# Equal rows of maxima and a tail with turned experts in a gated attention and mixture-of-experts kernel

## The edit

The row of maxima is written as 64 equal rows to partitions 0 to 63 of `qb`, against -1/64 in `kb`; the high parts move to partitions 64 to 127. In the tail, the normalised `z` is formed and transposed, experts are computed with their columns on partitions and tokens along the free dimension, in 4 tiles each of 16 columns of every expert, so that one transposed selection `b_sel`, each expert's weight repeated 16 times, gates all tiles. `rstd2` comes from GpSimd as a power of -0.5, the Sigmoid table takes the place of the Sqrt table after the last Exp, and the 10 warm-up matmuls behind the expert products go. `KT` is 4, `EJ` 16 and `KH` 2. ScalarE's work behind `zT` is the first half of `sg`, `us`, `ss`, the second half of `sg`; the copies of `hT` and `hsT` go. Of the two gating products `h` the second half comes first, behind `gated`, and the first half waits for `a_pool`. Cut to its core:

```diff
-    WARMUPS, WARMUPS_END, WARMUPS_ROUTE, WARM_ROWS = 14, 4, 10, 16
+    WARMUPS, WARMUPS_END, WARM_ROWS = 14, 4, 16
+    KT, EJ = E * I // P, P // E
+    KH = KT // 2
@@ sync
-                sp.dma_start(qb[0:DH, hs, :], qa[0:DH, hs, :]).then_inc(qb_copied[i - 1], 16)
+                sp.dma_start(qb[DH:P, hs, :], qa[0:DH, hs, :]).then_inc(qb_copied[i - 1], 16)
@@ gpsimd
-            nc.gpsimd.tensor_copy(qb[0:DH, 2 * a:2 * b, :], qa[0:DH, 2 * a:2 * b, :]).then_inc(qb_ready, 1)
+            nc.gpsimd.tensor_copy(qb[DH:P, 2 * a:2 * b, :], qa[0:DH, 2 * a:2 * b, :]).then_inc(qb_ready, 1)
+            pool.wait_ge(qb_ready, 1)
...
+            pool.wait_ge(var2_ready, 1)
+            nc.gpsimd.tensor_tensor(rstd2[:, :], var2[:, :], mhalf[:, :], ALU.pow).then_inc(rstd2_ready, 1)
             pool.wait_ge(us_ready, 1)
             pool.wait_ge(sg_ready, 1)
-            nc.gpsimd.tensor_tensor(h[:, 0:EP, :], sg[:, 0:EP, :], us[:, :, :], ALU.mult).then_inc(h_ready, 1)
+            pool.wait_ge(sel_ready, 1)
+            nc.gpsimd.tensor_tensor(au[:, 0:KH, :], sg[:, 0:KH, :], us[:, :, :], ALU.mult).then_inc(a_pool, 1)
@@ tensor
             pe.wait_ge(xcT_ready, 1)
...
+            mm(b_r[:, 0:E], xcT[:, :], wgus[:, C_ROUTER:C_ROUTER + E]).then_inc(r_done, 1)
+            pe.wait_ge(z_ready, 1)
+            nc.tensor.transpose(b_z[:, 0:P], z[:, :], ident[:, :]).then_inc(zT_done, 1)
+            pe.wait_ge(zT_ready, 1)
+            def expert_products(banks, base, half):
+                for k in range(KH):
+                    c0 = base + (half * KH + k) * P
+                    last = mm(banks[half][:, k * P:(k + 1) * P], wgus[:, c0:c0 + P], zT[:, :])
+                return last
+            expert_products(b_g, 0, 0).then_inc(g_done, 1)
+            expert_products(b_u, E * I, 0).then_inc(u_done, 1)
+            mm(b_sh[:, 0:P], wgus[:, C_SHARED:C_SHARED + 2 * I], zT[:, :]).then_inc(sh_done, 1)
+            expert_products(b_g, 0, 1).then_inc(g_done, 1)
+            expert_products(b_u, E * I, 1).then_inc(u_done, 1)
+            pe.wait_ge(sel_ready, 1)
+            nc.tensor.transpose(b_sel[:, 0:P], sel[:, 0:E, :].rearrange("p e j -> p (e j)"), ident[:, :]).then_inc(sel_spread, 1)
+            pe.wait_ge(ld_d, 32)
+            pe.wait_ge(hs_ready, 1)
+            mm(b_so[:, 0:DIM], hsT[:, :], wds[:, :]).then_inc(so_done, 1)
+            for n, half in enumerate((1, 0)):
+                pe.wait_ge(h_ready, n + 1)
+                for k in range(half * KH, (half + 1) * KH):
+                    last = mm(b_d[:, 0:DIM], h[:, k, :], wd[:, k, :], start=(k == KH), stop=(k == KH - 1))
@@ scalar
-                nc.scalar.activation(qb[DH:OW, 2 * u:2 * u + 2, :], bC[0:1, 0:2 * P].rearrange("p (h q) -> p h q", h=2),
+                nc.scalar.activation(qb[0:DH, 2 * u:2 * u + 2, :], bC[0:DH, 0:2 * P].rearrange("p (h q) -> p h q", h=2),
                                      ACT.Copy).then_inc(crow_ready, 1)
...
-            nc.scalar.activation(idle[:, 0:1], eps[:, 0:1], ACT.Sqrt)
+            nc.scalar.activation(idle[:, 0:1], eps[:, 0:1], ACT.Sigmoid)
...
             nc.scalar.activation(xcT[:, :], b_xc[:, 0:P], ACT.Copy).then_inc(xcT_ready, 1)
...
+            act.wait_ge(r_done, 1)
             act.wait_ge(rstd2_ready, 1)
-            nc.scalar.activation(sc[:, :], b_s[:, 2 * I:2 * I + E], ACT.Sigmoid, scale=rstd2[:, :]).then_inc(sc_ready, 1)
+            nc.scalar.activation(sc[:, :], b_r[:, 0:E], ACT.Sigmoid, scale=rstd2[:, :]).then_inc(sc_ready, 1)
+            act.wait_ge(zT_done, 1)
+            nc.scalar.activation(zT[:, :], b_z[:, 0:P], ACT.Copy).then_inc(zT_ready, 1)
             nc.scalar.activation(idle[:, 2:3], eps[:, 0:1], ACT.Silu)
...
@@ vector
-            nc.vector.memset(kb[DH:OW, :], -1.0)
+            nc.vector.memset(kb[0:DH, :], -1.0 / DH)
...
-            nc.vector.reciprocal(rstd2[:, :], std2[:, :]).then_inc(rstd2_ready, 1)
+            nc.vector.tensor_scalar(var2[:, :], mv2[:, 1:2], EPS, None, ALU.add).then_inc(var2_ready, 1)
             dve.wait_ge(rstd2_ready, 1)
...
+            nc.vector.tensor_scalar(z[:, :], xc[:, :], rstd2[:, :], None, ALU.mult).then_inc(z_ready, 1)
...
-            chosen = mark(nc.vector.scalar_tensor_tensor(sel[:, 0:E], rank[:, :], float(TOPK), sc[:, :], ALU.is_lt, ALU.mult))
+            nc.vector.scalar_tensor_tensor(sel[:, 0:E, :], rank[:, :].unsqueeze(2).broadcast_to([P, E, EJ]), float(TOPK),
+                                           sc[:, :].unsqueeze(2).broadcast_to([P, E, EJ]), ALU.is_lt, ALU.mult).then_inc(sel_ready, 1)
+            dve.wait_ge(ss_ready, 1)
+            nc.vector.tensor_tensor(hsT[:, :], b_sh[I:2 * I, 0:P], ss[:, :], ALU.mult).then_inc(hs_ready, 1)
+            dve.wait_ge(u_done, 2)
+            dve.wait_ge(sg_ready, 2)
+            gated = mark(nc.vector.tensor_tensor(au[:, KH:KT, :], b_u[1][:, 0:KH * P].rearrange("p (k q) -> p k q", q=P),
+                                                 sg[:, KH:KT, :], ALU.mult))
+            dve.wait_ge(sel_spread, 1)
+            for half in (1, 0):
+                ks = slice(half * KH, (half + 1) * KH)
+                nc.vector.tensor_tensor(h[:, ks, :], b_sel[:, 0:P].unsqueeze(1).broadcast_to([P, KH, P]), au[:, ks, :],
+                                        ALU.mult).then_inc(h_ready, 1)
...
```

More of the change, by code:

```diff
@@ L30, in flamingo_gated_moe @@
     FF_EARLY = FT - 1
-    EP = E // 2
+    KT, EJ = E * I // P, P // E
+    KH = KT // 2
     OW = DH + 1
@@ L69, in flamingo_gated_moe @@
         b_w, b_xc = bank[3], bank[6]
-        b_g, b_u, b_s = bank[0], [bank[5], bank[1]], bank[2]
-        b_hT, b_hsT = [bank[4], bank[7]], bank[6]
-        b_so, b_d = bank[5], bank[3]
+        b_g, b_u = [bank[0], bank[2]], [bank[1], bank[3]]
+        b_r, b_sh, b_z, b_sel = bank[4], bank[5], bank[7], bank[6]
+        b_so, b_d = bank[4], bank[7]
         xs = sb("xs", [P, DIM])
@@ L81, in flamingo_gated_moe @@
         wgus = sb("wgus", [P, 2 * E * I + 2 * I + E])
-        wd = sb("wd", [P, EP, DIM])
+        wd = sb("wd", [P, KT, DIM])
         wds = sb("wds", [I, DIM])
@@ L102, in flamingo_gated_moe @@
         qa = sb("qa", [P, H, P], F16)
-        qb = sb("qb", [OW, H, P], F16)
+        qb = sb("qb", [P, H, P], F16)
         ka = sb("ka", [P, J], F16)
-        kb = sb("kb", [OW, J], F16)
+        kb = sb("kb", [P, J], F16)
         vm = sb("vm", [P, JT, VW], F16)
@@ L121, in flamingo_gated_moe @@
         x1_sum = sb("x1_sum", [P, 1])
-        stats2, mv2, std2, rstd2 = sb("stats2", [P, 6]), sb("mv2", [P, 2]), sb("std2", [P, 1]), sb("rstd2", [P, 1])
+        stats2, mv2, var2, rstd2 = sb("stats2", [P, 6]), sb("mv2", [P, 2]), sb("var2", [P, 1]), sb("rstd2", [P, 1])
+        mhalf = sb("mhalf", [P, 1])
+        z, zT = sb("z", [P, DIM]), sb("zT", [P, P])
         xc = sb("xc", [P, DIM])
@@ L127, in flamingo_gated_moe @@
         diff_g, diff = sb("diff_g", [P, NG, NG]), sb("diff", [P, E, E])
-        sel = sb("sel", [P, E + 1])
+        sel = sb("sel", [P, E + 1, EJ])
         wsum, routed_scale = sb("wsum", [P, 1]), sb("routed_scale", [P, 1])
[L130 to L134, removed]
+        sg, us, au = sb("sg", [P, KT, P]), sb("us", [P, KH, P]), sb("au", [P, KT, P])
+        h = sb("h", [P, KT, P])
+        ss, hsT = sb("ss", [I, P]), sb("hsT", [I, P])
         base = sb("base", [P, DIM])
@@ L163, in flamingo_gated_moe @@
         xc_ready, xcT_done, xcT_ready = sem("xc_ready"), sem("xcT_done"), sem("xcT_ready")
[L164 to L169, removed]
+        var2_ready, rstd2_ready, sc_ready = sem("var2_ready"), sem("rstd2_ready"), sem("sc_ready")
+        z_ready, zT_done, zT_ready = sem("z_ready"), sem("zT_done"), sem("zT_ready")
+        r_done, g_done, u_done, sh_done = sem("r_done"), sem("g_done"), sem("u_done"), sem("sh_done")
+        sg_ready, us_ready, ss_ready = sem("sg_ready"), sem("us_ready"), sem("ss_ready")
+        a_pool, sel_ready, sel_spread, h_ready = sem("a_pool"), sem("sel_ready"), sem("sel_spread"), sem("h_ready")
+        hs_ready, so_done = sem("hs_ready"), sem("so_done")
         d_done, out_ready, stored = sem("d_done"), sem("out_ready"), sem("stored")
@@ L220, in _ @@
             nc.gpsimd.memset(eps[:, 1:2], EPS * EPS).then_inc(consts, 1)
-            pool.wait_ge(consts, 8)
+            nc.gpsimd.memset(mhalf[:, :], -0.5).then_inc(consts, 1)
+            pool.wait_ge(consts, 9)
             nc.gpsimd.affine_select(out=ties[:, :, :], in_=ties[:, :, :], compare_op=ALU.is_ge, fill=-TINY, base=0,
@@ L227, in _ @@
             pool.wait_ge(qh_ready, 1)
-            nc.gpsimd.tensor_copy(qb[0:DH, 2 * a:2 * b, :], qa[0:DH, 2 * a:2 * b, :]).then_inc(qb_ready, 1)
+            pool.wait_ge(consts, 10)
+            nc.gpsimd.tensor_copy(qb[DH:P, 2 * a:2 * b, :], qa[0:DH, 2 * a:2 * b, :]).then_inc(qb_ready, 1)
+            pool.wait_ge(qb_ready, 1)
             for n in range(SPLIT):
@@ L448, in _ @@
             pe.wait_ge(xcT_ready, 1)
[L449 to L455, removed]
@@ L458, in _ @@
```

(64 more changed lines are left out.)

## The computation

```python
# xattn: xn = LN(layernorm(x)); cn = LN(ctx)
q = heads(xn @ Wq) * 64 ** -0.5          # 16 heads of 64
k, v = split(cn @ Wkv)                   # one k, v for all heads, 512 rows
out = softmax(q @ k.T) @ v @ Wo + (silu(gate) * h) @ Wff2     # gate, h from xn @ Wff1
x = x + tanh(g_xattn) * out
# ffn, on n = layernorm(x), without gain
s = sigmoid(n @ gate_w.T)                # 8 experts, 4 groups of 2
# with the bias added: best 2 groups, of them the best 4 experts; weights s/sum(s) * 2.5
routed = sum_e w[:, e] * ((silu(n @ Wg[e]) * (n @ Wu[e])) @ Wd[e])   # I = 64
shared = (silu(n @ Wg_s) * (n @ Wu_s)) @ Wd_s
x = x + tanh(g_ffn) * (routed + shared)
```

## The kernel as it stood

| what | value |
|---|---|
| median of 3 runs | 52.47 us (52.21 to 52.61) |
| profiled execution, its own time | 52.4 us |
| its span on the slowest core (8 cores) | 50.6 us (49.7 to 50.6) |
| busy in the span: PE, ACT, DVE, POOL | 43.7, 37.0, 30.5, 19.0 us |
| matmul with `qa`, 128 rows, 256 columns (L299) | 272 ns |
| matmul with `qb`, 65 rows, 256 columns (L310) | 271 ns |
| `xc` transpose, 128x128 f32 (L446); its copy by ACT (L566) | 328 ns; 277 ns |
| variance of `x1` (L724): start, length | 39.48, 0.18 us |
| `std` on ACT (L568), then reciprocal on DVE (L726) | 0.28, 0.17 us |
| `scc` (L743) and `sel` (L750): starts | 41.94, 43.93 us |
| POOL `h`, 128x256 (L240): start, length | 43.93, 0.72 us |
| granted TensorE clock over the span, slowest core | 0.993 |

### Profiler output for the unedited kernel

The page is one execution under the profiler, slowest core; times in us unless marked ns, Lnnn a source line. Parts: engine busy times, 40 slices in busy tenths (PEclk is TensorE's granted clock), DMA queues, the critical chain, the costliest instruction groups (busy, mean ns, idle before and its releaser), DMA issues.

```text
span 50.6 us, 1158 instructions; the slowest of 8 cores (49.7 to 50.6 us)
## 1 busy us (share of the span) xinstructions
PE 43.7 (86%) x417; PEld 30.2 (60%) x417; DVE 30.5 (60%) x85; ACT 37.0 (73%) x83; POOL 19.0 (38%) x30
## 2 busy tenths in 40 slices
PE   2999968989998999698998989999999699939900
PEld 0333246968585959294958679898994364306700
DVE  2124864499899999945758497183215437896220
ACT  0643295999999999999999999997930599906000
POOL 4800000400007596989797989908000000220000
PEclk9999999999999999999999999999999999999997
DMA  0469330380033779892000000000000000000001
GB/s 0 118 180 210 126 123 0 84 330 0 0 78 78 78 228 249 309 370 92 11 0 6 13 0 0 6 13 0 0 0 0 0 0 0 0 0 0 0 0 52
DMA packets 1685, 3.49 MB, mean 69 GB/s; under 512 B 208, under 2 KB 1040, under 8 KB 1680
## 3 DMA queue, kind: packets, MB, share of 16 engines
q1 hardware_dynamic: 1392, 3.25, 23.0%
q10 hardware_dynamic: 288, 0.17, 1.1%
HBM read 3.16 MB, written 0.07 MB: 64 GB/s over the span
## 4 chain that ended last, share of the span: by engine, by line
ACT 37%; PE 29%; DMA 13%; issue 9%; DVE 6%; SPq 2%; DVEq 0%
PE ps L245 15%; DMA wq<-in_wq 13%; ACT p L507 12%; ACT ph L509 7%; ACT qb L495 5%; ACT qa L490 4%; ACT L543 3%; PE ps L310 2%; PE ps L342 2%; PE ps L347 2%; ACT oT L500 2%; PE ps L349 2%; PE ps L345 2%; SPq L188 2%; PE ps L462 2%
## 5 line engine op out<-in xcount | busy, mean ns | idle before, releaser
L235 POOL TENSOR_TENSOR pl<-p,ph 128x512 f16<-128x512 f32 x14 | 16.1, 1156 | 9.1 <-ACT ph L509 9.1
L669 DVE TENSOR_REDUCE mx<-ps 128x2 f16<-128x1024 f32 x8 | 9.8, 1224 | 1.6 <-PE ps L245 1.5
L507 ACT ACTIVATE p<-ps 128x512 f32<-128x512 f32 x16 | 9.7, 607 | 0.2
L245 PE MATMUL ps<-warm 128*16 128x512 f16 x28 | 8.8, 476 | 0.9 <-POOL warm L210 0.9
L509 ACT ACTIVATE ph<-ps 128x512 f16<-128x512 f32 x15 | 9.1, 608 | 0.0
L310 PE MATMUL ps<-qb,kb 65*128 65x256 f16 x32 | 6.1, 271 | 1.1 <-ACT qb L495 1.1
L347 PE MATMUL ps<-vm,ph 128*128 128x64 f16 x60 | 6.4, 195 | 0.0
L345 PE MATMUL ps<-vm,ph 128*128 128x65 f16 x60 | 6.3, 193 | 0.0
L349 PE MATMUL ps<-vm,pl 128*128 128x65 f16 x60 | 6.3, 192 | 0.0
L245 PEld LDWEIGHTS ps<-warm 128*16 128x16 f16 x28 | 2.7, 106 | 5.9 <-issue 3.5
L299 PE MATMUL ps<-qa,ka 128*128 128x256 f16 x32 | 6.1, 272 | 0.0
(11 more groups left out here) (118 smaller groups left out, 79.3 us busy)
## 6 DMA issues: line engine op xcount, KB each, us to landing
wof<-in_wof SPq DMA_DIRECT2D x1, 768.0 KB, 7.1
wgus<-in_wgus SPq DMA_DIRECT2D x1, 580.0 KB, 8.9
wq<-in_wq SPq DMA_DIRECT2D x1, 512.0 KB, 6.3
wf<-in_wf SPq DMA_DIRECT2D x1, 512.0 KB, 3.8
cs<-in_ctx SPq DMA_DIRECT2D x2, 128.0 KB, 3.4
wd<-in_wd SPq DMA_DIRECT2D x1, 256.0 KB, 7.6
qb<-qa SPq DMA_DIRECT2D x2, 96.0 KB, 2.1
pars<-in_par ACTq DMA_DIRECT2D x1, 103.0 KB, 4.2
```

Of the source, the lines that this page charges most:

```text
L235: nc.gpsimd.tensor_tensor(pl[:, n % PSLOTS, :], p32[:, n % PSLOTS, :], ph[:, n % PSLOTS, :], ALU.subtract).then_inc(pl_ready, 1)
L245: return nc.tensor.matmul(o, l, r, start=start, stop=stop)
L507: last = nc.scalar.activation(p32[:, n % PSLOTS, :], bank_of(n), ACT.Exp, scale=SM_SCALE)
L669: nc.vector.tensor_reduce(mx[:, hs], bM, AX_X, ALU.max).then_inc(mx_ready, 1)
```

## On the chip

Change in run time: -4.4%.

| what | before | after |
|---|---|---|
| median | 52.54 us (52.21 to 54.31, 4 runs) | 50.49 us (50.09 to 53.45, 4 runs) |
| profiled execution, its own time | 52.4 us | 50.09 us |
| span, slowest core (all cores) | 50.6 us (49.7 to 50.6) | 48.0 us (46.4 to 48.0) |
| first to last exponential's start, all cores | 19.73 to 19.77 us | 18.26 to 18.31 us |
| `xc` start to the end of the last step | 9.51 to 9.70 us | 7.75 us on seven cores, 8.71 us on core 3 |

The ratio is 0.956 (95% interval 0.947 to 0.9645): 4.4% faster. The median of 50.49 holds two executions (50.85 and 53.45) in which most cores of a die ran at a lower clock than usual; the ratio leaves those out, with the 54.31 of before, and rests on 50.09 and 50.13 after.

The account below looks back on a forecast made before the run. ScalarE's one queue and small VectorE steps were taken to order the tail; the summed steps put its last step at 46.7 instead of 48.29, 1.6 us off, with attention unchanged: 50.8 us, range 50.1 to 51.7.

Parts of the forecast that it names:

- In the attention part nothing moves: Attention: no time change expected, as ScalarE took 380 ns for 64 rows and 256 columns, 372 for one row.
- The tail's 1.6 us: Tail after the residual: the last VectorE step starts at 46.7 instead of 48.29, 1.6 us off.
- its last wait: Tail's end: VectorE's own sums and scale (0.6) and `base` (0.37) end later than the down projection, so set the last step.
- GpSimd's power: Tail, on the way to `rstd2`: 0.4 us, an estimate that no row shows.
- the rival in which it takes 2.5: Tail: GpSimd's power takes 2.5 us instead of 0.4, and the time is 52.9 us; no separate chance given.
- the transposed `z`: Tail: after `rstd2` at 40.3, `z` 0.3, its transpose 0.35 and copy 0.28 give `zT` at 41.3.
- ScalarE's four activations behind the Silu load: Tail: 0.41 + 0.41 + 0.3 + 0.41 us for `sg`, `us`, `ss`, `sg`, done at 44.3.
- A slower TensorE clock without the warm-up matmuls would cost only 0.1 to 0.3, since TensorE has slack there: Tail: taking out the warm-up matmuls may slow TensorE's clock, costing only 0.1 to 0.3 us because of slack.

## Looking back

### Why the prediction was right in its number and wrong in two of its steps

The forecast was 50.8 us (50.1 to 51.7), 1.6 us less than before and all of it from the tail; the kernel took 50.49, 4.4% less by the ratio. The main cause of the measured gain is not the one forecast. Moving the copies of the maxima to partition 0, with the tail as before, took the kernel from 52.28 to 50.81 us, 2.7 of the 4.4%. The new tail was worth more, 1.76 to 1.95 us, on cores with full clock, but on the slowest core a fall of TensorE's clock took 0.96 us of it back. Two steps missed, in opposite directions.

**"In the attention part nothing moves": wrong, and the larger part of the gain as measured.** The step compared mean lengths: 372 ns for a copy of one row, 380 for one of 64 rows, so no change. The lengths did stay (0.37 and 0.40 us). But ScalarE's neighbours overlap by about 0.1 us, and this copy overlapped neither, since it wrote from partition 64 while the exponentials around it start at partition 0. With the copy moved to partition 0, and the high parts moved out of its way, the kernel took 50.81 us instead of 52.28 (ratio 0.973, 0.969 to 0.977), and the stretch of the exponentials 18.3 us instead of 19.7. With 64 rows still written at partition 64 it took 52.34, and 52.37 when they were also read there; with one row at partition 0, 50.91. Two copies in a row at partition 64 overlapped each other, and neither of the exponentials around them. So the 64 equal rows are incidental, and the cause is the step from one start partition to another between neighbours. The trace of before had shown it: the copy began at 20.96 where the exponential ahead of it ended at 20.94, while two exponentials in a row started 0.48 us apart at a length of 0.62.

The saving of 0.31 us around one copy does not add up over eight (2.5 us), but to 1.5. On core 0 the distance from one copy to the next fell by 0.29 to 0.31 us in five of the units. One of the eight copies stands ahead of the first exponential, and the next two start 0.10 to 0.12 us behind the activation ahead of them, once TensorE has turned the maxima: ScalarE, now faster, waits there.

**The tail's 1.6 us: the mechanism held but for its last wait, the size was a little low.** The early Sigmoid table, the turned experts and the missing transposes of the gated products together brought 1.76 to 1.95 us on the cores with full clock (9.51 to 9.70 before, 7.75 after); no run takes them apart. GpSimd's power took 0.55 us instead of the 0.4 estimated, for which no row stood, so the rival in which it takes 2.5 did not come, and the transposed `z` was ready 0.2 us later than summed. ScalarE's four activations behind the Silu load started 0.16 to 0.26 us apart, where 0.3 to 0.41 had been summed, so they were done 5.02 us behind `xc` instead of 5.35. The last step then waited for the down projection and not, as forecast, for VectorE's own sums.

**"A slower TensorE clock without the warm-up matmuls would cost only 0.1 to 0.3, since TensorE has slack there": wrong.** On core 3 the clock fell to 0.50 (1.2 GHz) during the expert products, they took 3.45 us instead of 2.27, and the tail 8.71 instead of 7.75. The slack was about 0.2 us: at full clock the products ended at 41.92 on core 0 and VectorE's gating began at 42.17, behind ScalarE, as the sum had it. At half clock the products took 1.18 us more, outlasted ScalarE, and the gating stood idle for 1.01 us until they ended. Nor was it the ten warm-up matmuls taken out: those had stood behind the products, and the clock fell ahead of their place, behind the new steps for `z`, in which TensorE is busy for 0.88 of 2 us instead of 1.54. With four matmuls on zeros put into these gaps the kernel took 49.17 us, no core fell, and every tail was 7.75 us. So the clock ate 0.96 us of the tail's gain on the slowest core, and without that loss 49.2 us was to be had.

So 1.5 us in the attention part and 0.2 to 0.3 in the tail were missed on the one side, and 0.7 to 0.9 of lost clock on the other. They cancel in part; that the number held is luck, and says little for the sum.

The Trainium skill, "ScalarE: Activation LUTs", section "What ACT_TABLE_LOAD costs", states that ACTIVATEs back to back overlap by about 93 ns. The trace agrees for neighbours that start on the same partitions (mostly 0.09 to 0.16 us), and not for a neighbour that starts on others (a gap of 0.02 to 0.03 us); there the measurement decides. The Trainium skill, "TensorE: Matmul & The Clock Gate", section "What's actually happening", has the clock follow how busy TensorE has been; the fall to 0.50 behind a half idle stretch, and its absence when that stretch was filled, agree. Seven cores of the same execution kept 1.00 in the products behind the same gaps; what set core 3 apart stays open.

### What to carry to other kernels

Where one engine's queue is full, cost an instruction by the distance from the start of its predecessor to the start of its successor, not by its length; a gap of 0.02 us where others overlap by 0.1 is worth a look at the partitions. Put small ScalarE copies on the partitions on which their neighbours start, even at the price of equal rows or zeros. And when a change puts new steps of other engines ahead of TensorE's work, look at the granted clock of every core, since the time is that of the one that fell; filling the gaps brought 50.1 down to 49.2 us here.

### What the runs showed of the hardware

- ScalarE instructions one behind the other overlapped by mostly 0.09 to 0.16 us when both read and wrote from the same partition on (0 and 0, or 64 and 64), and had a gap of 0.02 to 0.03 us when one started at 0 and the other at 64. A changed output alone was enough (64 rows from partition 0 to 64: 19.76 to 19.79 us for the exponentials, as before). A changed input alone shows the same in one place: of the two copies of `qa` that follow each other in the kernel before, both to partition 0, the second reads from partition 64, and it started 0.01 us behind the end of the first. The count of rows, 1, 64 or 128, made no difference to whether they overlapped. Whether other start partitions, or other engines, behave so was not tried.
- The same gaps ahead of the same matmuls let the clock fall on some cores of one execution and not on others: seven tails of 7.75 us and one of 8.71 in the same execution.
- A power of one column by GpSimd took 0.55 us.
